# Row maxima written as bf16 straight into the transposed shift operand, in 32-head attention and unmasked cross-attention

### Which function is being tuned?

```python
def _L3_attn_ref(x, w_qkv, w_out, b_out, ln_gamma, ln_beta):       # 32 heads of 32
    ...
    dots = jnp.einsum('bhnd,bhmd->bhnm', q, k) * scale
    attn = jax.nn.softmax(dots, axis=-1)
    out = jnp.einsum('bhnm,bhmd->bhnd', attn, v)
    ...
def _L2_xattn_ref(x1, x2, Wq, bq, Wk, bk, Wv, bv, Wo, bo):         # 16 heads of 8, no mask
    ...
    scores = jnp.einsum('bhqd,bhkd->bhqk', Q, K) / jnp.sqrt(jnp.asarray(HEAD_DIM, Q.dtype))
    attn = jax.nn.softmax(scores, axis=-1)
    ctx = jnp.einsum('bhqk,bhkd->bhqd', attn, V)
```

### What does the change do?

In `Big` and in the unmasked `Cross` the two reductions write their result as bf16 directly into the operand that TensorE transposes. The float32 buffer in `Big`, the cast and the low part are gone; the low part's columns keep the zeros that they have from the start. TensorE's transpose now waits for the two reductions instead of for the subtraction. In `Big` the wait for the transpose of two groups before stands ahead of the reductions. The masked `Cross` stages keep three parts. The order of the slots is new, and the fillers go from 299 to 275 matmuls.

```diff
 FILLERS = {
-    "in.xT0": 12, "ret.s0.0": 12, "ret.yT0": 12, "ret.y.out0": 3, "ret.xT0": 12, "x0.pn0.1": 3, "ret.yT1": 10,
...
+    "in.xT0": 12, "ret.s0.0": 12, "ret.yT0": 12, "ret.y.out0": 3, "ret.xT0": 12, "x0.pv0.1": 5, "ret.yT1": 10,
...
 TURNS = (
-    "00000000000000010010110010010011110010100101010120101222101211201012020221011202102021201020321203331021023323"
...
+    "00000000000000010010110001010011101001010101010120122102101211201210220120120102102021021023021233320132303212"
...
 class Cross:
-                self.parts = 2 if keep is None else 3
+                self.parts = 1 if keep is None else 3
...
 def shifts_pe(self, pe, i, b):
-                pe.wait_ge(sig(L + ".shift"), CB * i + b + 1)
+                if self.parts == 1:
+                    for pair in range(2):
+                        pe.wait_ge(*psum.copied(f"{L}.m{i}.{b}.{pair}"))
+                else:
+                    pe.wait_ge(sig(L + ".shift"), CB * i + b + 1)
...
 def maxima_dve(self, dve, i, b):
+                if self.parts == 1:
+                    for pair in range(2):
+                        dve.eng.wait_ge(*psum.made(f"{L}.m{i}.{b}.{pair}"))
+                        v = psum.view(f"{L}.m{i}.{b}.{pair}").rearrange("p j (t i k) -> p j t i k", t=2, k=SK)
+                        of_pair = self.shifts[:, b, :, 2 * pair:2 * pair + 2, 0:4].rearrange("p t j i -> p j t i")
+                        V.tensor_reduce(of_pair, v, AX.X, ALU.max,
+                                        negate=True).then_inc(dve.read(f"{L}.m{i}.{b}.{pair}"), 1)
+                    return
...
 class Big:
-                b.mx = a(4, 2)
...
 def shifts(n):                      # big_pe
-                pe.wait_ge(sig("big.shift"), GROUPS * i + n + 1)
+                for pair in range(2):
+                    pe.wait_ge(*psum.copied(f"big.m{i}.{n}.{pair}"))
...
 def maxima(n):                      # big_dve
-                mx = big.mx.rearrange("p h t -> p t h")
-                dve.eng.wait_ge(*dve.own())
+                if n >= 2:
+                    dve.eng.wait_ge(*psum.made(f"big.hT{i}.{n - 2}"))
                 for pair in range(2):
...
-                    V.tensor_reduce(big.mx[:, 2 * pair:2 * pair + 2], v, AX.X, ALU.max,
+                    of_pair = shift_parts[:, n % 2, :, 2 * pair:2 * pair + 2, 0].rearrange("p t h -> p h t")
+                    V.tensor_reduce(of_pair, v, AX.X, ALU.max,
                                     negate=True).then_inc(dve.read(f"big.m{i}.{n}.{pair}"), 1)
-                if n >= 2:
-                    dve.eng.wait_ge(*psum.made(f"big.hT{i}.{n - 2}"))
-                dve.eng.wait_ge(*dve.own())
-                V.tensor_copy(shift_parts[:, n % 2, :, :, 0], mx).then_inc(dve.step(), 1)
-                dve.eng.wait_ge(*dve.own())
-                V.tensor_tensor(shift_parts[:, n % 2, :, :, 1], mx, shift_parts[:, n % 2, :, :, 0],
-                                ALU.subtract).then_inc(dve.flag("big.shift"), 1)
```

More of the change, by code:

```diff
@@ L64 @@
 TURNS = (
-    "00000000000000010010110010010011110010100101010120101222101211201012020221011202102021201020321203331021023323"
[L66 to L69, removed]
+    "00000000000000010010110001010011101001010101010120122102101211201210220120120102102021021023021233320132303212"
+    "03012033210230312012310310100032030101313100201210021210032121310201313213232101323123201120201203202012012113"
+    "13123132130212011312032021020321313202131302302213021231312110313130231010300300320100230231002000002023200321"
+    "02310220323023202022302332330201101101311300101131101121112123311213121131212122132213222222213213121322113232"
+    "3323332332323232332323323333333333333333332232323223233333333333"
 )
@@ L1252, in maxima_dve @@
                 dve.eng.wait_ge(*dve.own())
-                if self.parts == 3:
-                    V.tensor_tensor(self.rest, self.mx, parts[0], ALU.subtract).then_inc(dve.step(), 1)
-                    dve.eng.wait_ge(*dve.own())
-                    V.tensor_copy(parts[1], self.rest).then_inc(dve.step(), 1)
-                    dve.eng.wait_ge(*dve.own())
-                    V.tensor_tensor(parts[2], self.rest, parts[1], ALU.subtract).then_inc(dve.flag(L + ".shift"), 1)
-                else:
-                    V.tensor_tensor(parts[1], self.mx, parts[0], ALU.subtract).then_inc(dve.flag(L + ".shift"), 1)
+                V.tensor_tensor(self.rest, self.mx, parts[0], ALU.subtract).then_inc(dve.step(), 1)
+                dve.eng.wait_ge(*dve.own())
+                V.tensor_copy(parts[1], self.rest).then_inc(dve.step(), 1)
+                dve.eng.wait_ge(*dve.own())
+                V.tensor_tensor(parts[2], self.rest, parts[1], ALU.subtract).then_inc(dve.flag(L + ".shift"), 1)
             def out_dve(self, dve, i, b):
```

### What did one profiled run look like?

The page is one execution under the profiler, slowest core; times in us unless marked ns, Lnnn a source line. Parts: engine busy times, 40 slices in busy tenths (PEclk is TensorE's granted clock), DMA queues, the critical chain, the costliest instruction groups (busy, mean ns, idle before and its releaser), DMA issues. The chain is left out here.

```text
span 1297.5 us, 27470 instructions
## 1 busy us (share of the span) xinstructions
PE 1159.9 (89%) x10601; PEld 788.4 (61%) x10601; DVE 910.8 (70%) x2412; ACT 688.2 (53%) x1307; POOL 234.1 (18%) x335
## 2 busy tenths in 40 slices
PE   7789999999999999999889899797768898799975
PEld 4457767777777777676556575465445565456542
DVE  5472573646689859988888689957785866756376
ACT  2254464544564655455657546575426755377534
POOL 4320131203110120022201023011120112301122
PEclk8899999999999999999999999999969999899997
DMA  7002101111112101110000000000000000000000
GB/s 289 20 2 65 50 17 48 35 58 42 50 34 74 50 25 50 34 49 1 2 9 10 2 26 1 1 2 1 2 1 2 2 2 3 1 2 2 2 1 33
DMA packets 23288, 35.59 MB, mean 27 GB/s; under 512 B 4584, under 2 KB 12920, under 8 KB 22904
## 3 DMA queue, kind: packets, MB, share of 16 engines
q1 hardware_dynamic: 23160, 33.83, 8.3%
HBM read 32.77 MB, written 1.05 MB: 26 GB/s over the span
## 5 line engine op out<-in xcount | busy, mean ns | idle before, releaser
L2252 DVE TENSOR_REDUCE arena<-banks 128x4 f32<-128x1024 f32 x128 | 150.5, 1217 | 69.4 <-PE banks L2078 68.7
L1366 PEld LDWEIGHTS banks<-WE,arena 128*128 128x128 f32 x1536 | 180.2, 192 | 24.5 <-issue 23.6
L1366 PE MATMUL banks<-WE,arena 128*128 128x128 f32 x1536 | 182.6, 276 | 0.0
L1410 ACT ACTIVATE arena<-banks,BC 128x512 f32<-128x512 f32 x192 | 128.3, 691 | 94.3 <-PE banks L1350 94.1
L1350 PE MATMUL banks<-XT,WE 128*128 128x512 f32 x384 | 177.3, 597 | 0.5 <-ACT arena L1842 0.3
L2232 ACT ACTIVATE arena<-banks 128x1024 f32<-128x1024 f32 x128 | 124.1, 1022 | 63.2 <-PE banks L2103 63.2
L1450 DVE SCALAR_TENSOR_TENSOR R<-banks,arena,R 128x128 f32<-128x128 f32 x256 | 71.8, 343 | 103.2 <-PE banks L1366 102.6
L2333 POOL TENSOR_TENSOR arena<-arena 128x256 f32<-128x256 f32 x56 | 43.4, 774 | 379.8 <-ACT arena L2214 379.8
L615 ACT COPY arena<-banks 128x512 f32<-128x512 f32 x100 | 57.1, 587 | 99.7 <-PE banks L610 40.4
L1350 PEld LDWEIGHTS banks<-XT,WE 128*128 128x128 f32 x384 | 68.2, 190 | 65.7 <-issue 62.8
L1912 DVE TENSOR_TENSOR arena<-arena 128x512 f32<-128x512 f32 x144 | 100.8, 700 | 4.0
(11 more groups left out here) (333 smaller groups left out, 2117.0 us busy)
## 6 DMA issues: line engine op xcount, KB each, us to landing
WE<-in_weights SPq DMA_DIRECT2D x64, 256.0 KB, 2.9
WE<-in_weights SPq DMA_DIRECT2D x64, 128.0 KB, 2.2
WS<-in_weights SPq DMA_DIRECT2D x1, 2368.0 KB, 14.5
RW<-in_rows SPq DMA_DIRECT2D x1, 1032.0 KB
XALL<-in_x SPq DMA_DIRECT2D x4, 256.0 KB, 10.9
out_dram<-arena SPq DMA_DIRECT2D x4, 256.0 KB, 2.3
WS<-in_weights SPq DMA_DIRECT2D x1, 900.0 KB, 9.2
WS<-in_weights SPq DMA_DIRECT2D x1, 645.0 KB, 9.3
```

Of the source, the lines that this page charges most:

```text
L1366: ins = PE.matmul(v[:, tile(t)], self.HT[:, e % 2, j, tile(t)], self.W[:, (8 * i + e) % RING, 1, j], start=j == 0, stop=j == self.J - 1)
L1410: A.activation(self.HT[:, e % 2, j], psum.view(f"{self.L}.h{i}.{e}.{j}"), ACT.Relu, bias=bcol(self.p + "_b1", e * self.J + j))\
L2252: V.tensor_reduce(big.mx[:, 2 * pair:2 * pair + 2], v, AX.X, ALU.max, negate=True).then_inc(dve.read(f"big.m{i}.{n}.{pair}"), 1)
```

### How fast was the old version?

| | before |
|---|---|
| median of three runs | 1298.23 us (1296.92 to 1298.74) |
| the profiled execution | 1299.21 us, span 1297.5 us |
| PE (TensorE matmul) busy | 1159.9 us, 89% |
| DVE (VectorE) busy | 910.8 us, 70% |
| ACT (ScalarE) busy | 688.2 us, 53% |
| POOL (GpSimd) busy | 234.1 us, 18% |
| mean granted TensorE clock | 0.963 |
| span from 640 to 1238 us: PE busy, DVE busy | 513.74 and 429.51 of 598 us |

### Did it help?

Run time went down by 0.70%.

The new kernel takes 1289.63 us (median of four runs, 1286.09 to 1291.20), against 1298.22 us before on the same chip: ratio 0.9930, 95% interval 0.9912 to 0.9947, so 0.5 to 0.9% faster. The profiled execution took 1291.2 us, its span is 1289.5 us.

What follows compares the result with a forecast made beforehand. The prediction took TensorE to bound the kernel, with VectorE second. About 6 us from shorter waits and 4 us from fewer fillers summed to 10 us, giving 1288 us, range 1276 to 1300 us.

Steps and rivals of the forecast that it cites:

- TensorE bounds the kernel, and a shorter VectorE program pays only where TensorE waits for it.: Whole kernel: TensorE busy for 89% of the span, and for 514 of 598 us in the stretch of the 32-head groups.
- A bf16 result costs the reduction nothing.: VectorE's two reductions, 1217 ns each, were expected to take no longer with a bf16 result of eight values per partition.
- The removed instructions were hardly on the direct way from reduction to transpose.: Transposes waited only 1.9 us in all for the subtraction; the scores' large wait, 27.0 us, was for the reductions themselves.
- Each wait shrinks by 0.38 us or twice that, 8 to 17 us at most, and half of it, 6 us, is taken.: Where VectorE's queue made it late, 22 TensorE waits could shrink by the time removed from one or two earlier groups.
- 24 fillers fewer win 4 us, and the new order a few us either way, taken as none.: TensorE's removed fillers, 402 ns each, are 9.6 us, part turning back into waiting; the order's effect could not be read.
- TensorE falls to half clock once more and the time ends at 1308 us.: Strongest opposite case: less-occupied TensorE loses 10 us in another slow-clock stretch; slower by over 0.2% had chance 0.13.

### Why was the prediction right in its time and its cause, and wrong in two of its terms?

The kernel became 0.70% faster (1298.2 to 1289.6 us; forecast 1288 us). The main cause is VectorE's time in the 32-head attention: a cast of 185 ns and a subtraction of 195 ns, 64 times each, stood in VectorE's queue ahead of reductions that TensorE was waiting for. With the new code in the 32-head groups alone, and the old order and fillers, the kernel took 1289.6 us (ratio 0.9926). With the same two instructions put back into the new kernel on data that nobody reads, it took 1297.4 us (ratio 0.9999). TensorE's idle time was 130.8 to 131.3 us in the four kernels without the two instructions in the 32-head groups, and 136.5 to 139.0 us in the four with them or with the same work put back.

- *TensorE bounds the kernel, and a shorter VectorE program pays only where TensorE waits for it.* Right. TensorE's idle time fell from 137.6 to 130.8 us in the profiled executions, and its waits for this part of VectorE's work from 31.7 to 22.0 us. From 735 to 1068 us, where VectorE was busy for 77% of the time, the new code in the old order brought the kernel 9.8 us forward; in the next 144 us, with VectorE busy for 62%, it brought 0.1 us.
- *A bf16 result costs the reduction nothing.* Right: 1217 ns in float32, 1224 ns in bf16, under 1 us in all 128. The Trainium skill, "VectorE: DVE Perf Modes", section "The perf-mode tier table (the rule you actually need)", has `tensor_reduce` at its basic rate for every type and source; the trace agrees for this one, float32 from PSUM.
- *The removed instructions were hardly on the direct way from reduction to transpose.* Right for the main part. The transposes had waited 1.9 us for the subtraction, and putting the work back off that way took the gain back. A share for the shorter way, some 3 us (0.24%) by the ratios, is neither shown nor excluded.
- *Each wait shrinks by 0.38 us or twice that, 8 to 17 us at most, and half of it, 6 us, is taken.* The mechanism was right, the size somewhat too small: with the new code in the old order and with the old fillers the kernel took 1288.9 us against 1296.9, which is 8 us by the medians and 8.8 us by the ratio. The halving had no row behind it, and that 6 us is what TensorE's idle time fell by there (137.6 to 131.3 us) is luck. The rest of that gain, 3.0 us in the profiled pair, is the same matmuls in less time at a mean clock of 0.966 instead of 0.963, which the forecast did not count. One wait fell from 1.34 to 0.46 us, more than the 0.38 us removed, because before the late VectorE had also run into GpSimd.
- *24 fillers fewer win 4 us, and the new order a few us either way, taken as none.* This is the step that failed. With the old fillers in the new order, the new kernel took 1294.0 us (0.9975), so the new fillers are worth about 5.8 us there, through their number and their places; but the new order itself costs about 5.6 us against the old one. The traces show that cost as TensorE's busy time: the same 10601 matmuls take 1163.0 us in the new order and 1156.9 in the old, at a mean clock of 0.961 and 0.966, with the idle time unchanged. As a pair order and fillers bring nothing beside the new code (0.9932 without them, 0.9930 with them), and with the old code they cost 0.23%. That the sum came so close to the time was luck: a gain forecast for the fillers, which the order took back, stood in for a term of VectorE's queue that was sized too small.
- *TensorE falls to half clock once more and the time ends at 1308 us.* No second such stretch came: from 900 to 1000 us the mean granted clock is 0.86 before and after. The price was high as well: TensorE was busy for 14.4 of the 20 us in the two windows of 10 us near half clock in the kernel before, so at full clock it would have saved about 7 us, not 10 (an estimate from their busy times and clocks). Something smaller of this kind did come: all four kernels in the new order ran at a mean clock of 0.960 to 0.961; in the old order three, the kernel before among them, ran at 0.966, and only the one with the new code in the cross-attention alone at 0.961. The 6 us of busy time that the order costs go with it. Why the clock is lower in the new order stays open.

### What carries over to other kernels?

Short instructions on an engine that is not the bottleneck cost time wherever the bottleneck waits for later work in that engine's queue. So count them by the stretches in which that engine runs late, and not only by who reads their result. To learn which it is, put the same work back on data that nobody reads. When a change comes with a new schedule, time the code in the old schedule and the schedule with the old code before the gain is credited to either, and compare the bottleneck's idle and busy time as well as the total: here they told a saved wait from a change of clock.

### What did the runs show of the hardware that was not expected?

**The time of one unchanged kernel goes with TensorE's mean granted clock, by more than some of these changes.** With the new code in the unmasked cross-attention alone, VectorE runs 16 instructions fewer and the kernel is slower, 1301.2 us (ratio 1.0029). Its twelve runs had a mean clock of 0.961, the runs of the kernel before beside it 0.966. Among the twelve the time follows the clock: 1297.28 us at 0.968, 1306.39 us at 0.956. At 0.963 the two kernels meet, 1299.89 us here and 1298.77 to 1300.65 us before. So the loss goes with the clock; what lowered the clock was not found, and the times alone do not show that the clock sets the time, since longer waits could also lower the clock. In the windows at 0.52 and 0.50 before (from 940 and from 960 us), TensorE stood nearly throughout at the lower of its two levels, 1.2 GHz. It had just been idle for 4.1 us, up to 940.98 us, and for 6.4 us, up to 960.80 us, the second time for a layer norm (start us, duration, idle before and what ended it):

```profile
940.98 1.89 PE L2132 MATMUL banks<-R,spread_group 32*32 32x256 bf16 x32 [4.13 <-DVE R L2276]
...
960.80 1.46 PE L577 MATMUL banks<-ident,XALL 128*128 128x128 f32 x4 [6.38 <-ACT XALL L565]
```

**VectorE and GpSimd got in each other's way.** A minimum of two SBUF operands on VectorE (128x512 float32, a step of the sort) that started 0.37 us into a GpSimd addition took 1.22 us, where the median of its line is 0.684 us, and it ended 0.56 us after the GpSimd one. The Trainium skill, "SBUF — State Buffer", section "SBUF: two separate sides", describes such a pair as sharing a port that whichever starts first keeps for its whole instruction. The trace agrees in the main in this one case: 0.37 us in, the VectorE instruction took 0.54 us longer, while 0.66 us of the other were left, so it was held for most of the rest and not for all of it. With the new code in the old order the same VectorE step began 0.14 us ahead of GpSimd's addition and took its usual 0.69 us. So a VectorE queue that moves by some tenths of a microsecond can gain or lose more than that.
